# Masks of two chunks in one VectorE operation, in a graph attention layer on eight cores

**Profiler page.** One profiled execution on the slowest core, in us unless ns is written; L12 is line 12 of the kernel. 1 busy time (PEld: TensorE's weight loads), 2 busy tenths in 40 slices (PEclk: granted clock), 3 DMA queues, 4 the chain that ended last, 5 costly groups with the idle time before them and its releaser, 6 DMA issues. The chain is left out here.

```text
span 260.4 us, 9575 instructions; the slowest of 8 cores (252.3 to 260.4 us)
## 1 busy us (share of the span) xinstructions
PE 193.3 (74%) x4370; PEld 182.3 (70%) x4370; DVE 210.8 (81%) x385; ACT 167.6 (64%) x157; POOL 131.6 (51%) x112
## 2 busy tenths in 40 slices
PE   8499979776577999965995993999996199755000
PEld 8349856776577999965995993999996199754000
DVE  0021578999976999999999999999999979968870
ACT  4327829999986297862997993799990950032400
POOL 3050005888999999999950495000029600796000
PEclk9866899977977999979797998699999769967555
DMA  7899999999994200020002000000000000004111
GB/s 184 221 81 77 78 86 93 86 122 152 232 162 120 93 5 3 6 79 3 3 5 82 5 3 3 3 3 5 3 5 3 1 3 5 3 0 164 57 65 49
DMA packets 7886, 15.28 MB, mean 59 GB/s; under 512 B 544, under 2 KB 5408, under 8 KB 7840
## 3 DMA queue, kind: packets, MB, share of 16 engines
q0 software_dynamic: 1216, 4.20, 19.7%
q1 hardware_dynamic: 6480, 10.16, 14.1%
q10 hardware_dynamic: 144, 0.26, 0.4%
HBM read 25.04 MB, written 2.16 MB: 104 GB/s over the span
## 5 line engine op out<-in xcount | busy, mean ns | idle before, releaser
L534 PE MATMUL acc<-Xh,Gm 128*128 128x65 f16 x1024 | 150.7, 202 | 28.9 <-DVE Lm L615 25.8
L394 ACT ACTIVATE Us<-sB,dpos 128x1024 fp8e4<-128x1024 f32 x114 | 150.7, 1442 | 31.3 <-DVE Lm L615 25.0
L536 PE MATMUL acc<-Xh,Lm 128*128 128x65 f16 x1024 | 150.6, 202 | 5.8 <-issue 5.7
L535 PE MATMUL acc<-Xh,Gm 128*128 128x65 f16 x1024 | 150.6, 203 | 3.1 <-issue 3.1
L538 PE MATMUL acc<-Xh,Lm 128*128 128x65 f16 x1024 | 150.5, 203 | 0.0
L534 PEld LDWEIGHTS acc<-Xh,Gm 128*128 128x128 fp8e4 x1024 | 106.6, 104 | 30.4 <-DVE Lm L615 27.3
L536 PEld LDWEIGHTS acc<-Xh,Lm 128*128 128x128 fp8e4 x1024 | 106.7, 104 | 5.7 <-issue 5.7
L538 PEld LDWEIGHTS acc<-Xh,Lm 128*128 128x128 fp8e4 x1024 | 106.3, 104 | 3.5 <-issue 3.5
L535 PEld LDWEIGHTS acc<-Xh,Gm 128*128 128x128 fp8e4 x1024 | 105.9, 103 | 0.1
L615 DVE SCALAR_TENSOR_TENSOR Lm<-Us,Mt 128x1024 uint32<-128x1024 uint32 x32 | 52.5, 1642 | 0.0
L614 DVE TENSOR_TENSOR Gm<-Us,Mt 128x1024 uint32<-128x1024 uint32 x32 | 48.4, 1513 | 0.6
(11 more groups left out here) (119 smaller groups left out, 196.0 us busy)
## 6 DMA issues: line engine op xcount, KB each, us to landing
Mt<-adj_cols POOLq DMA_DIRECT2D x8, 512.0 KB, 23.2
sB<-score_rows SPq DMA_DIRECT2D x6, 512.0 KB, 9.6
xT<-x_cols SPq DMA_DIRECT2D x4, 512.0 KB, 8.7
xT<-x SPq DMA_DIRECT2D x2, 1024.0 KB, 30.5
out<-xT SPq DMA_DIRECT2D x1, 1024.0 KB, 4.5
out<-xT SPq DMA_DIRECT2D x1, 512.0 KB, 3.0
out<-xT SPq DMA_DIRECT2D x2, 256.0 KB, 2.2
wc<-w_cols ACTq DMA_DIRECT2D x1, 256.0 KB, 4.6
```

The costliest lines, as they stand in the source:

```text
L394: last = nc.scalar.activation(Us[q][:, :, c], sB[:, h, :], ACT.Relu, bias=dpos[:, h, 4 * q + c:4 * q + c + 1], scale=BIG, saturate=False)
L534: nc.tensor.matmul(to[:, 0:E1], upper, v[:, 0:E1], start=first, stop=False, skip_group_check=True)
L535: nc.tensor.matmul(to[:, 0:E1], upper, v[:, E1:2 * E1], start=False, stop=False, skip_group_check=True)
L536: nc.tensor.matmul(to[:, E1:2 * E1], lower, v[:, 2 * E1:3 * E1], start=False, stop=False, skip_group_check=True)
```

**Starting point.**

| what | value |
|---|---|
| time, median of 3 runs | 261.56 us (260.07 to 262.49) |
| the profiled execution: time, span of its slowest core | 262.15 us, 260.4 us |
| spans of the eight cores | 252.3 to 260.4 us |
| VectorE (DVE) busy | 210.8 us, 81% |
| TensorE (PE) busy | 193.3 us, 74% |
| ScalarE (ACT) busy | 167.6 us, 64% |
| GpSimd (POOL) busy | 131.6 us, 51% |
| Gm, line 614: 32 operations | 48.4 us, mean 1513 ns |
| Lm, line 615: 32 operations | 52.5 us, mean 1642 ns |
| TensorE's first matmul of a chunk (line 534) waiting for Lm | 25.8 us in 10 waits, longest 6.3 us |
| ScalarE's compare (line 394) waiting for Lm | 25.0 us in 8 waits, longest 7.1 us |

**Reference program.**

```python
h = einsum('bnd,hde->bhne', x, W)                # 2048 nodes, 256 features, 4 heads of 64
w = leaky_relu(e_src[i] + e_dst[j], 0.01)        # only where adj[i, j] == 1, else -1e9
dst = softmax(w, over j) @ h + bias
out = layernorm(relu(dst) + h) * gamma + beta    # within each head
y = layernorm(x + out)                           # over all 256 features
```

**Patch.** Us becomes one tensor, so that two neighbouring chunks are contiguous, and `masks` takes a width w: one Gm and one Lm operation then cover w chunks (2,048 words at w = 2), wait for both comparisons, both edge tiles and both slots, and signal gl_done by w at their end. Unit 0 keeps w = 1. In units 1 to 7 both comparisons of a pair stand ahead of its masks; what stood between the chunks of a pair (unit, looks, statistics) now stands behind the pair.

```diff
--- before.py
+++ after.py
@@ -105,7 +105,7 @@
         Mt = sb("Mt", [P, HALVES, Q, HALF, 4], F8)
         Gm = sb("Gm", [P, MASK_SLOTS, HALF, 4], F8)
         Lm = sb("Lm", [P, MASK_SLOTS, HALF, 4], F8)
-        Us = [sb(f"Us{i}", [P, HALF, 4], F8) for i in range(Q)]
+        Us = sb("Us", [P, Q, HALF, 4], F8)
         Xh = [sb(f"Xh{i}", [P, TILES, 4 * E1], F16) for i in range(H)]
         sB = sb("sB", [P, H, HALF])
         hx = sb("hx", [P, TILES, H, E1])
@@ -226,13 +226,13 @@
         flag_sum = sem("flag_sum")
         flag_set = sem("flag_set")
 
-        def edge_words(m):
-
-            return Mt[:, m // Q, m % Q].rearrange("p i c -> p (i c)").bitcast(U32)
-
-        def mask_words(t, k):
-
-            return t[:, k % MASK_SLOTS].rearrange("p i c -> p (i c)").bitcast(U32)
+        def words(t, i, w):
+
+            return t[:, i:i + w].rearrange("p w i c -> p (w i c)").bitcast(U32)
+
+        def edge_words(m, w=1):
+
+            return words(Mt[:, m // Q], m % Q, w)
 
         def rows_of(t):
 
@@ -391,7 +391,7 @@
                         act.wait_ge(sB_in[n], 16)
                 wait(act, gl_done, k - 3)
                 for c in range(4 - DVE_SHARE[n][q]):
-                    last = nc.scalar.activation(Us[q][:, :, c], sB[:, h, :], ACT.Relu,
+                    last = nc.scalar.activation(Us[:, q, :, c], sB[:, h, :], ACT.Relu,
                                                 bias=dpos[:, h, 4 * q + c:4 * q + c + 1], scale=BIG, saturate=False)
                 last.then_inc(u_done, 1)
 
@@ -597,23 +597,25 @@
                 else:
                     dve.wait_ge(sB_in[n], 16)
                 for c in range(4 - DVE_SHARE[n][q], 4):
-                    last = V.tensor_scalar(Us[q][:, :, c], sB[:, h, :], dneg[:, h, 4 * q + c:4 * q + c + 1],
+                    last = V.tensor_scalar(Us[:, q, :, c], sB[:, h, :], dneg[:, h, 4 * q + c:4 * q + c + 1],
                                            None, ALU.is_gt, saturate=False)
                 last.then_inc(v_cmp, 1)
                 compares[0] += 1
 
-            def masks(n, q):
+            def masks(n, q, w=2):
 
                 m, k = n // H * Q + q, 4 * n + q
+                slot = k % MASK_SLOTS
                 if n % H == 0:
-                    dve.wait_ge(adj_in[m], 16)
+                    for i in range(w):
+                        dve.wait_ge(adj_in[m + i], 16)
                 wait(dve, v_cmp, compares[0])
-                wait(dve, used, 2 * (k - MASK_SLOTS) + 2)
-                dve.wait_ge(u_done, k + 1)
-                u = Us[q][:].rearrange("p i c -> p (i c)").bitcast(U32)
-                V.tensor_tensor(mask_words(Gm, k), u, edge_words(m), ALU.bitwise_and)
-                V.scalar_tensor_tensor(mask_words(Lm, k), u, 0xFFFFFFFF, edge_words(m), ALU.bitwise_xor,
-                                       ALU.bitwise_and).then_inc(gl_done, 1)
+                wait(dve, used, 2 * (k + w - 1 - MASK_SLOTS) + 2)
+                dve.wait_ge(u_done, k + w)
+                u = words(Us, q, w)
+                V.tensor_tensor(words(Gm, slot, w), u, edge_words(m, w), ALU.bitwise_and)
+                V.scalar_tensor_tensor(words(Lm, slot, w), u, 0xFFFFFFFF, edge_words(m, w), ALU.bitwise_xor,
+                                       ALU.bitwise_and).then_inc(gl_done, w)
 
             def look(m):
 
@@ -754,7 +756,7 @@
             dve.wait_ge(xtot_done, 1)
             take_features(4)
             take_features(5)
-            masks(0, 0)
+            masks(0, 0, 1)
             take_features(6)
             take_features(7)
             dve.wait_ge(h_out, 8)
@@ -776,14 +778,14 @@
             V.tensor_scalar(dneg[:], sd[:, :, 1, :], -1.0, None, ALU.mult)
             take_features(10)
             take_features(11)
-            masks(0, 1)
+            masks(0, 1, 1)
             dve.wait_ge(exp_done, 2)
             V.tensor_scalar(Bx[:], Bx[:], SCALE, None, ALU.mult).then_inc(bx_done, 1)
             take_spread(1)
             for i in range(12, 16):
                 take_features(i)
-            masks(0, 2)
-            masks(0, 3)
+            masks(0, 2, 1)
+            masks(0, 3, 1)
             mean_parts()
             look(1)
             dve.wait_ge(h_out, TILES)
@@ -795,13 +797,12 @@
 
             for n in range(1, UNITS):
                 compare(n, 0)
+                compare(n, 1)
                 masks(n, 0)
                 if n == 1:
                     look(3)
                 if n == 2:
                     score_guard()
-                compare(n, 1)
-                masks(n, 1)
                 if n >= 6:
                     unit(n - 1)
                 if n == 4:
@@ -812,6 +813,7 @@
                 if n == 7:
                     head_stats(1, 2)
                 compare(n, 2)
+                compare(n, 3)
                 masks(n, 2)
                 if n < 6:
                     unit(n - 1)
@@ -824,8 +826,6 @@
                     head_factors(1, 0)
                     dve.wait_ge(res, 2)
                     out_stats(0, 0, HT, mv, var2, 1)
-                compare(n, 3)
-                masks(n, 3)
                 if n in (2, 4):
                     head_stats(0, n - 2)
                 if n == 5:
```

**After the run.** The edit saved 1.1% of the run time.

The changed kernel took 258.79 us in the median of 20 runs (256.78 to 261.45), the kernel before 261.06 us (259.57 to 263.45). The ratio is 0.9891, 95% interval 0.9865 to 0.9918: faster by 1.1%, 2.9 us by the ratio and 2.3 us between the medians. (The chip also has a second, slower state, in which some executions fall; every ratio in this text compares executions outside it, while the medians are over all executions, so the two can differ a little.) The profiled execution took 258.06 us; its slowest core had a span of 256.2 us, the eight cores 248.9 to 256.2 us.

A forecast was written before the change was run, and what follows sets the result against it. The prediction took VectorE, its queue and the order of that queue, to bound the kernel; -2.0 + 2.9 - 3.0 - 1.3 = -3.4 us gave 258.2 us, 8 times in 10 between 253.5 and 264.0 us.

The forecast's parts named there:

- Fewer operations: VectorE's masks: 28 operations fewer, each saving an estimated start of 0.07 us, words costing the same: -2.0 us.
- Unit 1: Pair waits for unit 0's last chunk; some 3.7 us of masks come out of hiding, a 0.8 us compare goes in: +2.9 us.
- The end: Unit 7: out_stats behind the pair, last masks perhaps 6 us earlier, half counted as TensorE has two chunks left: -3.0 us.
- `unit(6)`'s wait: Statistics moved behind unit 6's pair give TensorE its masks earlier, so `unit(6)` loses its wait: -1.3 us.
- The way to the other side: Pairs released only whole: 1 us lost in each of seven units, clock falling, 265 us; slower by over 1% had 0.21.

**Why the prediction came out, and which of its terms did not.**

The kernel became 1.1% faster, 258.8 us against 261.1 us. The main cause is that VectorE's mask operations wait less often for GpSimd. What they lasted beyond their length beside an idle GpSimd fell from 22.8 to 13.4 us a core. Each mask operation beside a busy GpSimd lasts some 0.7 us longer, whether it covers 1,024 words (1.93 us instead of 1.22 us) or 2,048 (3.00 us instead of 2.29 us), and with wide operations fewer pay: 19 of 36 a core were over 0.15 us longer, before it was 31 of 64. With the wide operations cut in two and all else left as changed, the kernel took 266.6 us, 8.4 us more by the ratios; with GpSimd idle the same cut cost 1.7 us by the ratios (2.4 us between the medians). Against this stand 5.1 us that the joint waits and the single signal of a pair cost, and an order that is worth nothing in sum: 0.4 + 5.1 - 8.4 = -2.9 us by the ratios. (The three are steps from kernel to kernel, so their sum is the whole by construction; the medians differ by 2.3 us.)

The prediction was 258.2 us, 0.6 us off. The total was right, its direction and the place of the bound too: VectorE's queue, though its digits did not stay at nine throughout, a seven and a six stand in unit 1. Most of the terms were not right, and their errors cancelled; that the total came so close is luck.

- **Fewer operations, -2.0 us, was mis-sized: it measured -8.4 us.** The step read "an operation carries a start of 0.07 us, the words cost the same". The start is right: with GpSimd idle a wide operation saved 0.07 us. The step left out the wait ahead of each start. It could be read in the kernel before: the operation that makes Gm, line 614, took 1.2 us in unit 5, where GpSimd rests, and 1.6 to 2.2 us in unit 2, for the same words. One line of each from its timeline:

```profile
99.78 2.16 DVE L614 TENSOR_TENSOR Gm<-Us,Mt 128x1024 uint32<-128x1024 uint32 x1
...
168.54 1.23 DVE L614 TENSOR_TENSOR Gm<-Us,Mt 128x1024 uint32<-128x1024 uint32 x1
```

Where the same work comes in two lengths, ask what it waits for in the longer one; here the wait came once per operation, so the number of operations counted.

- **Unit 1, +2.9 us: the mechanism was there, larger, and not to be had back by itself.** The step held that the pair, which needs a place that unit 0's last chunk holds, waits for TensorE to end unit 0. It did (5.9 us on the slowest core), and the next one waited for TensorE once more (8.5 us). With single masks and the old order in unit 1 alone, the kernel took 258.4 us, the same within the noise: the waits for TensorE fell from 12.3 to 2.7 us, and what was won went into masks beside GpSimd and a wait for the constants' load. What the joint waits cost over the whole kernel is 5.1 us; how that splits between waits for TensorE, waits for ScalarE's pair of compares (2.4 us a core with the wide operations cut in two) and TensorE's two chunks left at the end was not taken apart.
- **The end, -3.0 us, measured 0.** The step moved out_stats behind the last masks, so that these come earlier. The last masks ended 7.8 us earlier in the mean of the cores, better than the 6 us supposed, and the first evacuation began 5.0 us earlier. But the step took it for granted that what follows keeps its length. The stretch from the first evacuation of unit 7 to the second grew from 8.4 to 10.8 us, since VectorE's last normalisation now meets GpSimd's last head (its last four operations), which before had almost ended by then. With out_stats put back ahead of the last masks, and these made one chunk at a time, the ratio was the same (0.9890); with GpSimd's last head left out the kernel gained 3.0 us.
- **`unit(6)`'s wait, -1.3 us:** the wait is gone on every core, but one of 0.6 us in the mean has come up ahead of `unit(5)`. What this is worth by itself was not measured; the new order as a whole, with single masks, gave a ratio of 1.0015.
- **The way to the other side, 265 us,** rested on 1 us lost in each of seven units to the pair's release. The loss was real (5.1 us), and with narrow operations the kernel did take 266.6 us. What kept the changed kernel from that is the term that was sized too small.

**What to carry to other kernels.**

Look at one instruction's lengths where another engine works and where it rests; where each pays a fixed surcharge, as the masks did here, the number of operations is the lever, and wider ones pay less often. Joining two operations also joins their waits and their signal, and that has a price of its own: price it separately, by cutting the operation in two while the joint waits stay. Time won on one engine ahead of a shared stretch is won only as far as that engine doesn't run into the other one sooner: follow it to the end of the span.

**What the hardware showed beside this.**

Tiny operations pay the surcharge too, and more of it: in the changed kernel on the slowest core an addition of 16 elements in each partition (line 666) took 0.18 us beside an idle GpSimd and 1.30 us beside a busy one. GpSimd pays as well: an operation that needs 1.06 us alone took 1.9 us behind a narrow mask and 3.0 us behind a wide one, so wide masks hold it up for longer each time.

TensorE stopped in the middle of a chunk, with nothing in the profile that it waited for: for up to 6.1 us at a time on the changed kernel's slowest core and 7.5 us on another, and for up to 6.1 us in the kernel before. From 45 to 115 us the stops of over 1 us come to 13.3 us a core in the changed kernel and 12.3 us before, so they are little of the difference between the two. What they waited for stands in the trace of the DMA queue that the page lists as q8, of the kind "instruction", which brings blocks of 16,384 bytes: each of the 68 such stops, on all cores of both kernels, ended 1.2 to 1.7 us after a block had landed. On the changed kernel's slowest core, for example, blocks landed at 81.4 and 90.0 us, and TensorE went on at 82.7 us, after a stop of 6.1 us, and at 91.4 us, after one of 2.3 us; both lie in the time before VectorE's wait for it ended at 92.1 us. So the waits of units 1 and 2 are in part waits for TensorE's instructions. The DMA engines were nearly full there (share 0.95 from 65 to 90 us on that core, 0.12 from 90 to 95 us, 0.72 from 65 to 90 us in the kernel before); that this is what held the blocks up is likely, but was not tried.
